# Segment maxima of a graph attention layer by scans, and column indices spread over the partitions by TensorE

### What does this kernel compute?

```python
# attention layer; every node also has an edge to itself
h = (relu(layernorm(x)) @ W.T).reshape(n, 4, 32)
alpha = leaky_relu(a_src[src] + a_dst[dst], 0.2)      # per edge and head
m = segment_max(alpha, dst, n)                        # the segment maxima
e = exp(alpha - m[dst]); e = e / segment_sum(e, dst, n)[dst]
x = x + segment_sum(h[src] * (e[:, :, None] + 1.0), dst, n)
# three relational layers
h = relu(layernorm(x)); y = h
for l in range(3):
    W = einsum('rb,bio->rio', comb[l], basis[l])
    agg = segment_sum((y @ W[r] for each relation r)[edge_type, src], dst, n)
    y = relu(agg + y @ w_loop[l] + bias[l]) + y
return x + y
```

### What does the change do?

Two parts. (1) The 198 tiles (padded to 224) are cut into 32 chunks of 7 whole tiles, one chunk and head per partition as a run of 896 slots. A forward and a backward `tensor_tensor_scan` (add -1e30 where the destination changes, then max) replace the seven doubling steps; a second pair of scans starts from what the other chunks' ends hold of the same segment. On TensorE the turns of the logits now stand ahead of the 13 products for the relation coefficients. (2) The broadcast DMA `col_i` is gone. The column destinations come once as a 128 x 198 table; for each group GpSimd copies three columns to `cur_f`, TensorE transposes each, broadcast along the free axis, into bank 0, which the last layer's product of the same step also uses, and VectorE compares with that bank. The last layer's product waits for the comparison. The stores of `same` have a semaphore of their own, so the comparison no longer waits for the stores of the projections.

```diff
-            def a_load(place):
-                    wait(sp, a_same, g - 1)
-                    sp.dma_start(col_i[u]..., col_dst...partition_broadcast(P)).then_inc(a_col[u], 16)
...
+            def copy_cols(place):
+                    pool_wait(a_col, g - 1)
+                    nc.gpsimd.tensor_copy(cur_f[u][:, :], col_f[:, g * G:(g + 1) * G]).then_inc(a_cur, 1)
...
+            def spread_cols(place, k):
+                    pe.wait_ge(a_cur, g + 1)
+                    done(pe, n_out, k + 1)
+                    wait(pe, a_same, g)
+                    for j in range(G):
+                        last = nc.tensor.transpose(psum[0][:, j * P:(j + 1) * P], cur_f[u][:, j:j + 1].broadcast_to([P, P]), ident[:, :])
+                    last.then_inc(a_col, 1)
...
-                    dve.wait_ge(a_col[u], 16 * (i + 1))
-                    wait(dve, a_st[u], 48 * i)
-                    nc.vector.tensor_tensor(same[u][:, :, :], col_i[u][:, :, :], dst_i...
+                    dve.wait_ge(a_col, g + 1)
+                    wait(dve, a_ss[u], 16 * i)
+                    nc.vector.tensor_tensor(same[u][:, :, :], psum[0][:, 0:G * P]..., dst_f...
...
                 if in_range(u):                     # last_layer, TensorE
                     done(pe, n_out, u)
+                    if g is not None:
+                        pe.wait_ge(a_same, g + 1)
...
-            while d < P:                            # 7 times, 5 operations each
-                order.mark(nc.vector.tensor_tensor(differ..., scan_i..., scan_i..., ALU.not_equal))
-                ... up, down, best ...
+            def runs(values, initials):
+                order.mark(nc.vector.tensor_tensor_scan(ahead, apart[:, 0:RUN], values, initials[0], ALU.add, ALU.max))
+                return nc.vector.tensor_tensor_scan(best[:, ::-1], apart[:, 1:RUN + 1][:, ::-1], ahead[:, ::-1], initials[1], ALU.add, ALU.max)
+            order.mark(runs(banks[:, 0:2, :]..., (-BIG, -BIG)))
...
+            order.mark(nc.vector.tensor_reduce(beyond[:, :], pick[:, :, :], AX.X, ALU.max))
+            runs(best, (beyond[:, 0:1], beyond[:, 1:2])).then_inc(m_t, 1)
```

More of the change, by code:

```diff
@@ L37 @@
 TAIL = TURNS - (UNITS - 4 - LOAD_AHEAD) // 3 - 1
-BLOCKS = -(-NT // 32)
+CHUNKS = P // HEADS
+BLOCKS = -(-NT // CHUNKS)
+RUN = BLOCKS * P
 CT = P // REL
@@ L52 @@
 ROUND = 3
-CONSTS, LATER_CONSTS = 8, 10
+CONSTS, LATER_CONSTS = 8, 11
 MERGED = 2 * J + 2 * G
@@ L99, in wait, with program @@
         eng.wait_ge(sem, value)
-def program(nc, x, src, dst_cols, col_dst, next_dst, dst_gather, type_rows, scan_dst, tile_ends, consts, W, att,
+def program(nc, x, src, dst_cols, col_cols, next_dst, dst_gather, type_rows, scan_dst, tile_ends, consts, W, att,
             basis, comb, w_loop, bias, out):
@@ L142, in program @@
         s_later = sem("s_later")
-        s_types, s_mixed, s_coef = sem("s_types"), sem("s_mixed"), sem("s_coef")
+        s_types, s_mixed, s_coef, s_cols = sem("s_types"), sem("s_mixed"), sem("s_coef"), sem("s_cols")
         s_order = sem("s_order")
@@ L200, in program @@
         dst_f = sb("dst_f", [P, NT])
+        col_i, col_f = sb("col_i", [P, NT], i32), sb("col_f", [P, NT])
+        cur_f = [sb(f"cur_f{u}", [P, G]) for u in range(2)]
         repeat_f = sb("repeat_f", [P, NT])
@@ L206, in program @@
         type_i = sb("type_i", [P, COEF_BLOCKS * P], i32)
-        type_or_pick = sb("type_or_pick", [P, COEF_BLOCKS * P])
-        is_type = type_or_pick[:, :].rearrange("p (k c) -> p k c", c=P)
+        is_type = sb("is_type", [P, COEF_BLOCKS, P])
         type_sel = sb("type_sel", [P, 1 + CT])
@@ L215, in program @@
         tilesel = sb("tilesel", [P, 32])
[L216 to L226, removed]
+        scores = sb("scores", [P, 2, BLOCKS * CHUNKS * HEADS])
+        logit, own = scores[:, 0, :], scores[:, 1, :]
+        scan_i = sb("scan_i", [P, RUN], i32)
+        ends_i = sb("ends_i", [P, 2, CHUNKS], i32)
+        ends_f = sb("ends_f", [P, 2])
+        run_bufs = hT_all[:, :, :].rearrange("p a b -> p (a b)")
+        apart = run_bufs[:, 0:RUN + 1]
+        ahead, best, top, fold = (run_bufs[:, k * RUN + 2:(k + 1) * RUN + 2] for k in (1, 2, 3, 4))
+        edge_max = sb("edge_max", [P, 2, CHUNKS])
+        pick = sb("pick", [P, 2, CHUNKS])
+        beyond = sb("beyond", [P, 2])
         xg = [sb(f"xg{u}", [P, 2, G, D]) for u in range(2)]
@@ L231, in program @@
         e0 = [sb(f"e0{u}", [P, 2, G, W0]) for u in range(2)]
-        col_i = [sb(f"col_i{u}", [P, G, P], i32) for u in range(2)]
         same = [sb(f"same{u}", [P, G, P]) for u in range(SLOTS_G)]
@@ L256, in program @@
         a_x = [sem(f"a_x{u}") for u in range(2)]
-        a_col = [sem(f"a_col{u}") for u in range(2)]
+        a_col, a_cur = sem("a_col"), sem("a_cur")
         a_h, a_t, a_ht, a_m, a_e0, a_al, a_same = (sem("a_" + n_) for n_ in ("h", "t", "ht", "m", "e0", "al", "same"))
         a_st = [sem(f"a_st{u}") for u in range(2)]
+        a_ss = [sem(f"a_ss{u}") for u in range(2)]
         a_stx = [sem(f"a_stx{u}") for u in range(2)]
@@ L389, in _ @@
             constants(s_later,
-                      (dst_i[:, :], dst_cols), (next_i[:, :], next_dst), (type_i[:, :], type_rows),
+                      (dst_i[:, :], dst_cols), (col_i[:, :], col_cols), (next_i[:, :], next_dst), (type_i[:, :], type_rows),
                       (headsel[:, :], consts[:, c:c + P]), (tilesel[:, :], consts[:, c + P:c + P + 32]),
                       (comb_rows[:, :], comb), (type_sel[:, :], consts[:, TYPE_CONST:TYPE_CONST + 1 + CT]),
-                      (scan_i[:, :, :], scan_dst.rearrange("p (b c) -> p b c", b=BLOCKS)),
+                      (scan_i[:, :], scan_dst),
                       (ends_i[:, :, :], tile_ends.partition_broadcast(P)),
@@ L410, in store_unit @@
                     sp.dma_start(unit_rows(table, u), rows[v][:, :, :]).then_inc(n_st[k][v], 16)
-            def a_load(place):
-                g, u, _ = place
-                if g is not None:
-                    wait(sp, a_same, g - 1)
-                    sp.dma_start(col_i[u][:, :, :].rearrange("p j c -> p (j c)"),
-                                 col_dst.rearrange("t c -> (t c)")[bass.ds(g * (G * P), G * P)].partition_broadcast(P))\
-                        .then_inc(a_col[u], 16)
             def x_store(place):
@@ L429, in same_store @@
                     sp.wait_ge(a_same, g + 1)
-                    sp.dma_start(slot_rows(same_tab, g), same[u][:, :, :]).then_inc(a_st[u], 16)
+                    sp.dma_start(slot_rows(same_tab, g), same[u][:, :, :]).then_inc(a_ss[u], 16)
             def product_store(place):
@@ L440, in step @@
                 at, group = places(k, v, i)
-                same_store(group(1))
+                same_store(group(0))
                 store_unit(at(1), 0, n_h0, h0n, h_tab[0])
@@ L447, in step @@
                 store_unit(at(1), 1, n_rows[0], h1n, h_tab[1])
-                a_load(group(-3))
                 product_store(group(1))
@@ L455, in _ @@
             for u in range(2):
-                sp.wait_ge(a_st[u], 48 * TURNS)
+                sp.wait_ge(a_st[u], 32 * TURNS)
+                sp.wait_ge(a_ss[u], 16 * TURNS)
                 sp.wait_ge(a_stx[u], 16 * TURNS)
@@ L569, in gather_x @@
                         gather_rows(xg[u][:, k, j, :], x, index[:, g * G + j:g * G + j + 1], a_x[u])
+            def copy_cols(place):
+                g, u, _ = place
+                if g is not None:
+                    if g == 0:
+                        pool.wait_ge(s_cols, 1)
+                    pool_wait(a_col, g - 1)
+                    nc.gpsimd.tensor_copy(cur_f[u][:, :], col_f[:, g * G:(g + 1) * G]).then_inc(a_cur, 1)
             def put_places(first, n):
@@ L578, in step @@
                 gather_x(group(-5), 1)
+                copy_cols(group(-3))
                 if k == 0:
@@ L696, in edge_product @@
                     act.wait_ge(a_m, g + 1)
-                    wait(act, a_st[u], 48 * i)
+                    wait(act, a_st[u], 32 * i)
                     wait(act, a_al, g - 1)
@@ L726, in _ @@
             act.wait_ge(m_t, 7)
-            for k, a in enumerate((logit[:, 0:NT * HEADS], own)):
+            for k, a in enumerate((logit[:, 0:NT * HEADS], own[:, 0:NT * HEADS])):
                 last = nc.scalar.activation(weights[:, :].rearrange("p (t k h) -> p t k h", k=2, h=HEADS)[:, :, k, :],
@@ L859, in _ @@
             nc.vector.tensor_copy(bias_rows[:, :, :], bias_sum[:, LAYERS - 1:LAYERS, :].broadcast_to([P, J, D])).then_inc(s_bias, 1)
-            nc.vector.memset(logit, 0.0)
+            nc.vector.memset(scores[:, :, :], 0.0)
             for k in range(UG):
@@ L866, in _ @@
             nc.vector.tensor_copy(dst_f[:, :], dst_i[:, :])
-            nc.vector.tensor_copy(ends_f[:, :, 0], scan_i[:, :, P - 1])
-            nc.vector.tensor_copy(ends_f[:, :, 1], scan_i[:, :, 1])
+            nc.vector.tensor_copy(col_f[:, :], col_i[:, :]).then_inc(s_cols, 1)
```

(105 more changed lines are left out.)

### What does the profiler show before the change?

How to read it: one execution, slowest core, us unless ns; L and a number is a source line. 1 busy time by engine, 2 the same in 40 slices (tenths; PEclk the granted TensorE clock), 3 DMA queues, 4 the chain that set the end, 5 groups by cost and what they waited for, 6 DMA issues and landing times.

```text
span 2445.2 us, 52623 instructions
## 1 busy us (share of the span) xinstructions
PE 2033.0 (83%) x11099; PEld 1516.9 (62%) x11195; DVE 1773.8 (73%) x6053; ACT 1442.2 (59%) x4136; POOL 1567.3 (64%) x1591
## 2 busy tenths in 40 slices
PE   4977788889999981799996999979999787777774
PEld 3756667777777761688895555546666454444543
DVE  6867678889998977777773888857777565555553
ACT  4866677888888871466674555546565343333332
POOL 3655566666776777777401777666665477777776
PEclk9998899999999995899997999989999898888887
DMA  4899999999999992588896788755555443344341
GB/s 142 246 210 216 204 239 241 261 246 273 279 284 264 278 256 55 162 279 285 276 302 214 233 254 260 236 152 175 172 172 172 126 128 116 113 120 121 122 121 53
DMA packets 401263, 492.59 MB, mean 201 GB/s; under 512 B 62725, under 2 KB 319678, under 8 KB 401184
## 3 DMA queue, kind: packets, MB, share of 16 engines
q1 hardware_dynamic: 350432, 417.40, 58.2%
q0 software_dynamic: 50752, 74.36, 13.1%
HBM read 262.72 MB, written 232.82 MB: 203 GB/s over the span
## 4 chain that ended last, share of the span: by engine, by line
PE 37%; POOL 20%; DMA 14%; issue 12%; DVE 9%; ACT 5%; SPq 2%; DVEq 0%; POOLq 0%; ACTq 0%
PE banks L1426 15%; POOL out L557 8%; POOL hT_all L551 7%; DMA l_tab<-e 6%; POOL xg L551 4%; PE banks L1440 4%; DMA xg<-in_x,dstg_i 3%; PE banks L1243 3%; PE banks L1372 2%; PE banks L1363 2%; PE banks L1439 2%; PE banks L1417 2%; DMA on<-xd_tab 2%; ACT ah L625 2%; PE banks L1276 2%
## 5 line engine op out<-in xcount | busy, mean ns | idle before, releaser
L551 POOL DMA_INDIRECT hT_all<-h_tab,src_row x594 | 572.0, 963 | 408.0 <-SPq L328 189.1
L1170 DVE SCALAR_TENSOR_TENSOR msg<-banks,coef,msg 128x128 f32<-128x128 f32 x1782 | 528.8, 344 | 366.5 <-ACT msg L800 360.2
L1426 PE MATMUL banks<-basis_sb,pairT 128*128 128x512 f32 x1188 | 658.8, 639 | 1.6 <-DVE msg L1170 1.0
L800 ACT ACTIVATE msg<-banks,coef 128x128 f32<-128x128 f32 x594 | 218.1, 367 | 378.2 <-PE banks L1426 372.7
L551 POOL DMA_INDIRECT xg<-in_x,src_i x198 | 193.1, 975 | 203.6 <-ACT ah L625 110.7
L791 ACT COPY pairT<-banks 128x255 f32<-128x255 f32 (+1 forms) x594 | 196.3, 331 | 177.5 <-PE banks L1417 174.8
L1439 PEld LDWEIGHTS banks<-wl,pairT 128*128 128x128 f32 x792 | 161.2, 204 | 212.3 <-issue 155.2
L1440 PEld LDWEIGHTS banks<-msg,same 128*128 128x128 f32 x1188 | 203.3, 199 | 95.9 <-issue 58.1
L551 POOL DMA_INDIRECT src_row<-place_tab,src_i x198 | 210.1, 1061 | 67.0 <-issue 63.8
L557 POOL DMA_INDIRECT place_tab<-slot_row,last_idx x198 | 200.8, 1014 | 60.3 <-issue 59.1
L1440 PE MATMUL banks<-msg,same 128*128 128x128 f32 x1188 | 237.8, 283 | 1.3 <-ACT msg L813 1.3
(11 more groups left out here) (174 smaller groups left out, 4423.3 us busy)
## 6 DMA issues: line engine op xcount, KB each, us to landing
same<-same_tab SPq DMA_DIRECT2D x264, 192.0 KB
l_tab<-e SPq DMA_DIRECT2D x132, 192.0 KB
both<-l_tab SPq DMA_DIRECT2D x66, 384.0 KB
xn<-in_x SPq DMA_DIRECT2D x98, 256.0 KB
h_tab<-h0n SPq DMA_DIRECT2D x98, 256.0 KB
h_tab<-h2n SPq DMA_DIRECT2D x98, 256.0 KB
h_tab<-h1n SPq DMA_DIRECT2D x98, 256.0 KB
out<-on SPq DMA_DIRECT2D x98, 256.0 KB
```

Source lines behind the costliest of these rows:

```text
L551: nc.gpsimd.indirect_dma_start(out=rows, out_offset=None, in_=table, in_offset=bass.IndirectOffsetOnAxis(ap=index, axis=0)).then_inc(ready ...
L800: nc.scalar.activation(msg[j % UG][:, :], psum[2 + j % 3][:, 0:D], ACT.Copy, scale=coef[:, l, bass.ds(LG * i + j, 1), 0]).then_inc(e_first, 1)
L1170: nc.vector.scalar_tensor_tensor(out=msg[j % UG][:, :], in0=psum[2 + j % 3][:, b * D:(b + 1) * D], scalar=coef[:, l, bass.ds(LG * i + j, 1 ...
L1426: nc.tensor.matmul(psum[2 + j % 3][:, :], pairT[j % UG][:, P:2 * P], basis_sb[:, l, :], start=True, stop=True)\
```

### How fast was the old version?

| what | before |
|---|---|
| median time | 2426.69 us |
| profiled execution, time / span | 2446.99 / 2445.2 us |
| granted TensorE clock, mean | 0.928 |
| busy PE / DVE / ACT / POOL | 83% / 73% / 59% / 64% |
| DMA, mean | 201 GB/s |

### What was expected?

The prediction took the DMA engines to bound most of stage one and a serial chain of passes to bound the maxima. Savings of 44 + 30 = 74 us gave 2353 us, between 2325 and 2385 us.

### What happened to the run time?

Change in run time: +4.4%.

The kernel became slower: 2527.77 us (median of 4 runs, 2525.2 to 2530.89) against 2424.77 us for the kernel before (median of 4, with one run more than the three behind the 2426.69 us), ratio 1.0436 with a 95% interval of 1.0397 to 1.0474. The prediction was 2353 us and faster.

The account below looks back on a forecast made before the run.

Parts of the forecast that it names:

- The maxima: Between stage one and the exponentials: the new chain of scans takes 22 to 28 us of 69 us, saving 41 to 47 us.
- a scan at one to two elementwise passes: In the maxima: each scan costs between one and two passes of about 1 us, the four 4 to 9 us.
- The failed step: In stage one: removing the broadcast DMA, less TensorE's new work, was taken to save 30 us.
- the broadcast's bytes: In stage one: 10.6 of 179.37 MB, about 6%; if time goes with bytes, 700 us would lose 41 us.
- TensorE's 198 turns: In stage one: three turns a group, 66 times, add 27 us of TensorE work where it has little slack late.
- The way to the other side: Stage one: shared bank 0 locks TensorE, VectorE, GpSimd in step; with turns 125 us lost, 2478 us; slower given 0.03.
- the DMA engines bound stage one: DMA engines limit most of stage one, at shares of 0.98 and 1.04 from 100 to 500 us.

### Why was the prediction wrong?

**The main cause.** The change is slower because GpSimd's small copy of the column indices stands, in the order of GpSimd's program, behind six gathers that wait for ScalarE's layer norm of the edge rows. TensorE idled 123.9 us in front of the transposes that need the copy (the spread). With the copy moved one step earlier and ahead of the gathers, and nothing else changed, that idle time was 0.0 us and the kernel took 2348.2 us instead of 2527.8 us: 0.9758 (0.9693 to 0.9823) of the kernel before, where the change took 1.0436 of it.

**The maxima, forecast to save 41 to 47 us: right.** They fell from 69.1 to 22.4 us, and the kernel with the scans alone took 2365.0 us beside 2411.8 us for the kernel before, 46.8 us less. The prediction put a scan at one to two elementwise passes; it took 2.02 to 2.08 us where an elementwise pass over the same 896 elements took 1.09 us, so 1.9 passes. The Trainium skill ("DVE: opcode table, instruction layouts, handler registers and perf-mode slots", section 6, Datapath and trigger behaviour) says that the built-in `tensor_tensor_scan` runs at half throughput; the traces agree with these 1.9.

**The failed step: stage one would get 30 us shorter.** It got 128.0 us longer between the two traces, and some 150 us by the medians. The sum had terms for the broadcast's bytes and for TensorE's 198 turns, and none for a wait of TensorE on GpSimd: the copy that feeds the turns was put at nothing. By what it adds that is nearly right (66 copies of 0.2 us); what counted was where it stands. The trace of the kernel before already showed what would be in front of it. This is its row for GpSimd's gathers waiting for ScalarE's norm, from 100 to 918 us (us, times, longest):

```profile
POOL xg L551 <- ACT ah L625: 83.5, 25, 9.8
```

Six gathers take another 7.5 us. A wait on GpSimd's result puts all of that in front of TensorE, and TensorE's own work was in front of the norm. In the change a turn (three units of nodes and two groups of edges) took 30.3 us on average (65 steps of a group, two to a turn, from the first spread at 49.2 us to the last at 1034.3 us), with the copy moved 24.8 us (50.4 to 857.5 us).

**The way to the other side, held at 3%, had the direction but the wrong mechanism.** It was that sharing bank 0, the PSUM bank that the spread and the last layer's product both use, ties the engines and stalls TensorE by 1.5 us for each group. In the changed kernel the waits came at every other group and were about 4 us long, and they came from GpSimd's queue: with the copy moved and bank 0 shared as before, TensorE waited 3.7 us in all for the comparison.

**That the DMA engines bound stage one, so that its time goes with its bytes: not borne out.** The DMA share of 0.95 to 1.04 was read as full engines. The broadcast put back beside the moved copy, 12.7 MB that nobody reads, cost 5.7 us between medians, 2354.0 us against 2348.2 us, with overlapping intervals, and 266 GB/s were moved where 253 GB/s had been. Some 41 us, as by the bytes, are excluded; up to 20 us are not. What was full late in stage one was TensorE: with the copy moved it was busy 192.2 of 200 us from 500 to 700 us, at a DMA share of 0.93 (busy us of PE PEld DVE ACT POOL, clock, DMA share, GB/s):

```profile
500.00:700.00 200.00, 192.17 (x1300) 159.56 (x1324) 187.26 (x682) 180.77 (x446) 149.14 (x168) 1.00 0.93 265
```

The forecast 2353 us is close to the 2348.2 us of the kernel with the copy moved, but by luck and through other terms: of stage one's 30 us the spread gave some 17 us between medians (2365.0 us with the scans alone), and those intervals overlap too. Where the 17 us come from, if they are real, is open; giving the matrices' stores their own semaphore, with the scans and without the spread, only moved VectorE's wait from stores to loads (ratio 0.9779, 0.9719 to 0.9839, against 0.9802 for the scans alone).

### What carries over to other kernels?

Before one engine is made to wait for a small operation on another, look at what stands ahead of that operation in its engine's program order and what those instructions wait for: a 0.2 us copy cost some 165 us by the ratios (180 us between the medians) by its place, and one moved line gave it back. Put the producer of something that was known from the start ahead of whatever can block, as early as its double buffer allows. A DMA share near 1 does not by itself say that fewer bytes will be faster; add bytes, and see how much moves.

### What did the runs show of the hardware?

In one turn of the changed kernel the spread came at 582.01 and again at 612.75 us, 30.7 us later; with the copy moved it came at 587.10 and 611.09 us, 24.0 us. The loss in that turn, 6.7 us, is more than TensorE's wait of 4.0 us for GpSimd's copy. The stretches of this turn of the changed kernel (window, busy us of PE PEld DVE ACT POOL, granted clock, DMA share, GB/s) and two rows of its timeline show the rest:

```profile
596.00:604.70 8.70, 8.64 (x63) 7.62 (x64) 8.17 (x31) 8.38 (x22) 3.93 (x5) 1.00 0.87 220
...
608.60:612.70 4.10, 0.14 (x2) 0.00 (x0) 2.12 (x7) 1.18 (x4) 3.10 (x5) 0.89 0.92 288
612.70:618.50 5.80, 5.54 (x18) 4.38 (x20) 2.61 (x11) 2.95 (x8) 2.14 (x3) 0.50 0.51 184
```

```profile
600.93 1.02 PE L1268 MATMUL banks<-hT_all,wl 128*128 128x512 f32 x2
...
614.72 1.91 PE L1268 MATMUL banks<-hT_all,wl 128*128 128x512 f32 x2 [0.22 <-issue]
```

TensorE was idle for nearly all of 4.1 us and then had 0.50 of its clock, 1.2 of 2.4 GHz, for the 5.8 us in which the late work was to be caught up; the same two products took 1.91 us instead of 1.02 us. An estimate from these rows: half of the 5.54 us busy there, 2.8 us, is what the lower clock cost, and 4.0 + 2.8 us comes near the 6.7 us of the turn. The mean over stage one is smaller. From the first spread to the last, first in the change, then with the copy moved:

```profile
49.20:1034.30 985.10, 818.22 (x4996) 677.84 (x5090) 724.13 (x2618) 701.43 (x1696) 571.05 (x641) 0.89 0.76 204
50.40:857.50 807.10, 749.65 (x4996) 621.31 (x5089) 718.09 (x2617) 691.49 (x1696) 570.03 (x638) 0.98 0.94 249
```

The same 4996 records of TensorE were busy 68.6 us longer in the change, at a mean granted clock of 0.89 instead of 0.98, and TensorE was idle 109.4 us longer; together these are the 178.0 us between the two stretches. The Trainium skill ("TensorE: Matmul & The Clock Gate", Part 1) tells of the levels 1.2 and 2.4 GHz and that the clock goes by how busy TensorE has been of late; this trace agrees, with its 0.50 behind the idle stretch. So here a wait that came back every turn was paid for twice, once as idle time and once in slower products behind it.
